# Heads' attention on one core: where the side work of a step stands on VectorE, ScalarE and GpSimd

## The chip, the cores and the metric

The kernel runs on one core of a Trainium2 chip. The time is that of the device for one execution in microseconds (us), the median over runs. Engines are called as in the profile: PE (TensorE, matmuls), DVE (VectorE), ACT (ScalarE), POOL (GpSimd), SP (SyncE, which only issues DMAs here). Each engine works through its own instruction stream in the order in which the program wrote it; semaphores order the engines among each other.

## The reference

32 batches of 128 tokens with 128 features pass through a graph attention (four rounds), then through a block with ordinary attention of 16 heads, a layer norm, a mixture of eight experts and a second layer norm. The change lies in the second block:

```python
attn_out = _mha(x, in_proj_w, in_proj_b, out_proj_w, out_proj_b)   # 16 heads of 8
x = _layernorm(x + attn_out, ln1_g, ln1_b)
gp = softmax(xt @ w_group + b_group);  g_idx = argmax(gp);  g_prob = max(gp)
ep_sel = softmax(expert logits of group g_idx);  e_prob = max(ep_sel)
h = relu(xt @ w1[e] + b1[e]);  y = h @ w2[e] + b2[e]
x = _layernorm(x + g_prob * e_prob * y, ln2_g, ln2_b)
```

Each token goes to one expert. So the kernel has to choose the expert of each token, give it a place among the tokens of that expert, and scatter its row to that place in memory, before tiles of one expert are read back and multiplied.

## The kernel before

The program has three parts: the graph attention up to about 290 us, the heads' attention from there to about 510 us, and the experts to the end. The change is in the second part, a software pipeline over `u in FLOW` (u = -2 to 32) that PE, DVE, ACT and POOL each walk in their own order. A step u handles one batch; four batches (b = u % 4 = 0, 1, 2, 3) make a group. `group(u, back)` gives the group that is `back` groups away, so `nxt` and `later` are coming groups whose queries and keys are prepared now, and `norm` is the group that finished its attention two groups ago and is normalised and routed now (from u = 8 on).

The main chain of a step is:
- PE writes the turned scores of batch u into the four banks of ST (`turned_scores`, L1067) and adds the negated row maxima (L1072). It also makes the plain scores of batch u + 2 in SC (`scores`, L1054).
- ACT makes the exponentials (`exponentials`, L2065, two halves).
- DVE takes the row maxima of batch u + 2 (`row_tops`, L1548, two halves). POOL splits them into three bfloat16 parts (`top_parts`, L713 to L719, four small operations), PE turns these (L1080), and ACT copies them out (`tops_turned`, L2078) for the next step's L1072.
- PE weighs the values with the exponentials of batch u - 1 (`weigh`, L1091); ACT copies that out (`outputs_out`, L2072); PE turns it (L1100); DVE divides by the sums (`normalise`, L1560 and L1563); PE turns it again (L1105); ACT copies it (`heads_turned`, L2084); PE projects it (`residual`, L1111 and L1112); DVE copies that out with its bias (`residual_out`, L1573) and takes statistics (`norm1_stats`, L1579).

PE may begin L1067 of a step only when DVE has copied the residual out, and, one step after b = 1, when DVE has copied out the values of the next group (`value_out`, L1537). It may begin `weigh` only when the first half of the row maxima of batch u + 2 is done.

The side work of a group is spread over its four steps:
- POOL: at b = 0 the inverse standard deviation (`norm1_power`, L652) and three masked key copies (`mask_keys`, L692), at b = 1 a fourth and two masked query copies (`mask_queries`, L700), at b = 2 the rows to be scattered (`rows_x1`, `rows_x`: L665, L668, L658), at b = 3 three of the four scatters (L684, an indirect DMA that POOL issues), the fourth at the next b = 1.
- ACT: at b = 1 the normalised rows (`norm1_out`, L2091, four activations), at b = 2 the gate's exponentials (`gate_exps`, L2097 and L2098) and the other two masked query copies (`mask_queries`, L2057). Each step but b = 1 has one copy of a projection: `query_out`, `cond_out` (L2043), `key_out`.
- DVE: `norm1_logits` (L1619 `shift`, L1621 `lgr`) and a chain of 21 small operations, `route`, called links 0 to 20: links 0 to 5 choose the group of experts (`lg`, `gm`, `dg`, `pick`, `sm`, `oh`, L1635 to L1646), 6 to 11 the expert, 12 the ranks from PE, 13 to 20 the slot (`slot_i`, L1670), the weight (`den`, L1676) and the counts.

Of the kernel before, what the change touches and what calls it, by code (L numbers as in the profile page):

```python
# [16 lines left out]
GB = 4  # L17
# [93 lines left out]
def build(nc, x, xT, adj, mask, weights, rowvecs, consts, ids, w1, w2, b2, out):  # L111
# [3 lines left out]
    with ExitStack() as ctx:  # L115
# [405 lines left out]
        def _(pool):  # L521
# [153 lines left out]
            def scatter(p, b):  # L675

                if b + 1 < GB:
                    row_id(p, b + 1)
                if b == 0:
                    pool.wait_ge(S("route_chain"), p * ROUTE + SLOT_LINK)  # L680
                    pool.wait_ge(S(early(p, "row_x")), nth(p))
                    pool.wait_ge(S("row_x1"), p + 1).then_inc(S("passed"), 1)
                pool.wait_ge(S("row_ids"), p * GB + b + 1)
                pool.indirect_dma_start(sorted_rows, bass.IndirectOffsetOnAxis(ap=slot_i[:, p % 2, b:b + 1], axis=0),  # L684
                                        rows[:, p % 2, b, :], None, bounds_check=DUMMY - 1, oob_is_err=False)\
                    .then_inc(S(f"scattered{p % 2}"), 16)
# [9 lines left out]
            def mask_queries(g):  # L696

                pool.wait_ge(S("query_ready"), g + 1)
                for i in (0, 1):
                    pool.tensor_tensor(q_m[:, g % 2, i, :], q_s[:, g % 2, :],  # L700
                                       C("hmask")[:, i:i + 1].broadcast_to([128, GT]), ALU.mult)\
                        .then_inc(S("qm_pool"), 1)
# [19 lines left out]
            for u in FLOW:  # L722
                nxt, b, more = group(u, 1)
                norm, _, normed = group(u, -2)
                if b == 0 and normed:
                    norm1_power(norm)
                if b == 0 and more and nxt > 0:
                    mask_keys(nxt, (0, 1, 2))
                if u == GB - 1:
                    pool.wait_ge(S("padded"), 16 * (EXPERTS + 1))  # L730
                if b == 1 and more and nxt > 0:
                    mask_keys(nxt, (3,))
                    mask_queries(nxt)
                if b == 2 and normed:
                    rows_x1(norm)
                    rows_x(norm)
                    row_id(norm, 0)
                if u == B - 2:
                    for n in range(GB):
                        scatter(norm, n)  # L740
                elif b == 3 and normed and u < B - 2:
                    scatter(norm, 0)
                if batch(u + LEAD):
                    top_parts(u + LEAD)
                if b == 3 and normed and u < B - 2:
                    scatter(norm, 1)
                    scatter(norm, 2)
                if b == 1 and GB * 3 < u < B:
                    scatter(norm - 1, 3)

# [580 lines left out]
        def _(dve):  # L1331
# [459 lines left out]
            for u in FLOW:  # L1791
                nxt, b, more = group(u, 1)
                done, _, whole = group(u, -1)
                norm, _, normed = group(u, -2)
                if batch(u + LEAD):
                    row_tops(u + LEAD)
                if u == -1:
                    gate_centred()
                if u == 0:
                    gate_folded()  # L1800
                if b == 0 and normed and u < B:
                    norm1_logits(norm)
                    route(norm, range(0, 2))
                if u > B - 1 - LEAD:
                    normalise(u - 2)
                    if b == 2 and normed:
                        route(norm, range(12, 13))
                    residual_out(u - 4)
                else:
                    if batch(u - 4):  # L1810
                        residual_out(u - 4)
                    if b == 1 and more and nxt > 0:
                        value_out(nxt, Y0)
                    if b == 2 and normed:
                        if norm == COUNTED - 1:
                            first_counts()
                        route(norm, range(12, 13))
                    if batch(u - 2):
                        normalise(u - 2)
                if batch(u - 4):  # L1820
                    norm1_stats(u - 4)
                if u == B:
                    norm1_logits(norm)
                    route(norm, range(0, 2))
                if b == 0 and normed:
                    route(norm, range(2, 6))
                if b == 1 and normed:
                    route(norm, range(6, 12))
                if b == 2 and normed:
                    route(norm, range(13, ROUTE))  # L1830
                if b == 3 and whole:
                    norm1_variance(done)
                if u == B - GB - 1:
                    first_full()
                    first_ends()
                if u == B - GB:
                    first_rows()
                if u == B - 1:
                    rows_x(G - 2)
                    first_taken()  # L1840
# [68 lines left out]
        def _(act):  # L1909
# [141 lines left out]
                act.wait_ge(S("key_mm"), g + 1)  # L2051
                act.activation(k_s[:, g % 2, :], src, ACT.Identity, bias=bias("ik")).then_inc(S("key_ready"), 1)

            def mask_queries(g):
                act.wait_ge(S("query_ready"), g + 1)
                for i in (2, 3):
                    act.activation(q_m[:, g % 2, i, :], q_s[:, g % 2, :], ACT.Copy, scale=C("hmask")[:, i:i + 1])\  # L2057
                        .then_inc(S("qm_act"), 1)

# [44 lines left out]
            for u in FLOW:  # L2104
                nxt, b, more = group(u, 1)
                later, _, far = group(u, 2)
                norm, _, normed = group(u, -2)
                if batch(u):
                    exponentials(u)
                if b == 0 and more and nxt > 0:  # L2110
                    query_out(nxt, Y0)
                if b == 2 and far and later > 1:
                    cond_out(later, Y0)
                if b == 3 and far and later > 0:
                    key_out(later, Y0)
                if u > B - 1 - LEAD and batch(u + 1):
                    tops_turned(u + 1)
                if batch(u - 1):
                    outputs_out(u - 1)
                if u <= B - 1 - LEAD and batch(u + 1):  # L2120
                    tops_turned(u + 1)
                if batch(u - 3):
                    heads_turned(u - 3)
                if b == 1 and normed:
                    norm1_out(norm)
                if b == 2:
                    if normed:
                        gate_exps(norm)
                    if more and nxt > 0:
                        mask_queries(nxt)  # L2130

            def rest(k):
                if k == 0:
# [102 lines left out]
```

## Time and profile before

| | before |
|---|---|
| median of 3 runs | 604.68 us (603.28 to 604.95) |
| the profiled execution: its own time | 608.48 us |
| the profiled execution: span of its instructions | 606.6 us |
| busy share of the span: PE, DVE, ACT, POOL | 86%, 72%, 65%, 47% |
| busy PE, DVE, ACT, POOL | 520.3, 436.5, 393.5, 285.9 us |
| mean granted TensorE clock | 0.962 |

The span runs from the first to the last instruction. A busy share is an average over three parts with different limits, so no engine's share says what bounds the heads' attention. What does is read from the order in which its engines wait for each other in one group of four steps.

### The profile page before, as it was taken

To read this page: it belongs to the slowest core of one execution; us is meant where nothing else is said; L and a number is where in the kernel's file an instruction comes from. 1 tells how busy PE (TensorE), PEld (TensorE's weight loads), DVE (VectorE), ACT (ScalarE), POOL (GpSimd) and SP (SyncE) were. 2 spreads that over 40 slices of the span, in tenths; PEclk is the share of its full clock that TensorE was granted. 3 is DMA by queue.
4 is the path that set the end of the run, shared out by engine and by line. 5 is a ranking of instruction groups with operands and counts; after the bars stand their busy time and mean duration, and the time that the engine had idled before them with its cause. 6 is when DMAs were issued, how large, how long until landed. Compare 5 with 4: busy or idle time off the path is not lost. (4 is left out here: it accounts for less than half of the span.)

```text
span 606.6 us, 14354 instructions
## 1 busy us (share of the span) xinstructions
PE 520.3 (86%) x4673; PEld 346.0 (57%) x4673; DVE 436.5 (72%) x1177; ACT 393.5 (65%) x1097; POOL 285.9 (47%) x511
## 2 busy tenths in 40 slices
PE   6787889999999999989789988888887777778881
PEld 3565556766666776654445554555544455556661
DVE  3687768888888888867546677776868677966663
ACT  4324678787888878787476666657576564656671
POOL 0663663223232222120534458576767634777565
PEclk9978989999999999999899999999999899889796
DMA  8500799999995000000100000001050105234310
GB/s 340 247 2 3 202 286 278 283 284 280 287 281 157 0 0 0 1 2 0 36 3 1 2 2 29 27 27 38 19 184 19 46 11 153 91 107 116 103 52 10
DMA packets 48534, 60.76 MB, mean 100 GB/s; under 512 B 2488, under 2 KB 45509, under 8 KB 47574
## 3 DMA queue, kind: packets, MB, share of 16 engines
q1 hardware_dynamic: 45686, 53.59, 31.6%
q0 software_dynamic: 2784, 6.37, 3.0%
q8 instruction: 35, 0.57, 0.4%
q14 instruction: 29, 0.24, 0.1%
HBM read 18.30 MB, written 42.10 MB: 100 GB/s over the span
## 5 line engine op out<-in xcount | busy, mean ns | idle before, releaser
L1548 DVE TENSOR_REDUCE nm<-SC 128x8 f32<-128x1024 f32 x64 | 75.3, 1218 | 31.4 <-PE SC L1054 31.2
L1442 DVE TENSOR_REDUCE room_w<-SC 128x512 f32<-128x2048 f32 x32 | 73.3, 2290 | 14.0 <-PE SC L907 14.0
L2065 ACT ACTIVATE room_p<-ST 128x1024 f32<-128x1024 f32 x64 | 61.9, 1021 | 19.1 <-PE ST L1072 19.1
L592 POOL TENSOR_TENSOR spread<-parts,units 128x48 bf16<-128x48 bf16 x32 | 8.8, 275 | 130.6 <-DVE parts L1432 130.6
L1971 ACT ACTIVATE room_w<-room_w,shift 128x128 f32<-128x128 f32 x128 | 50.0, 392 | 16.8 <-DVE shift L1449 16.7
L778 POOL DMA_INDIRECT out<-room_v,id_r x39 | 39.5, 1012 | 21.3 <-DVE room_v L1901 11.6
L2072 ACT ACTIVATE room_w<-SC 128x512 f32<-128x512 f32 x32 | 19.2, 599 | 45.4 <-PE SC L1091 41.0
L1962 ACT ACTIVATE room_w<-ST,cv 128x128 f32<-128x128 f32 x128 | 36.7, 368 | 15.7 <-PE ST L922 15.5
L684 POOL DMA_INDIRECT sorted_rows<-room_w,slot_i x32 | 33.0, 1031 | 24.0 <-issue 18.0
L713 POOL CAST room_w<-nm 128x16 bf16<-128x16 f32 x32 | 8.2, 258 | 75.3 <-DVE nm L1548 75.3
L922 PEld LDWEIGHTS ST<-room_w 128*128 128x128 f32 x256 | 33.1, 192 | 16.9 <-issue 16.2
L1067 PE MATMUL ST<-room_v,room_w 32*128 32x512 f32 x256 | 37.3, 651 | 6.4 <-issue 4.7
L1980 ACT ACTIVATE room_w<-room_w,inv 128x128 f32<-128x128 f32 x128 | 41.1, 409 | 1.2 <-DVE inv L1454 1.2
L619 POOL TENSOR_TENSOR ctx_t<-room_w 128x512 f32<-128x512 f32 x24 | 30.9, 1288 | 21.1 <-PE SC L907 21.1
L876 PE MATMUL ST<-room_w 128*128 128x136 f32 x256 | 37.3, 291 | 3.9 <-ACT turned L1988 2.2
L1091 PE MATMUL SC<-room_p,room_w 128*32 128x128 f32 x1024 | 35.4, 280 | 3.2 <-DVE nm L1548 2.2
L876 PEld LDWEIGHTS ST<-room_w 128*128 128x128 f32 x256 | 34.2, 200 | 6.3 <-issue 3.3
L922 PE MATMUL ST<-room_w 128*128 128x128 f32 x256 | 34.3, 277 | 3.6 <-issue 3.6
L1054 PE MATMUL SC<-room_v,room_w 32*128 32x512 f32 x256 | 34.6, 604 | 0.0
L938 PE MATMUL ST<-room_w,w 128*128 128x512 f32 x64 | 32.9, 595 | 0.8 <-ACT room_w L1962 0.8
L1091 PEld LDWEIGHTS SC<-room_p,room_w 128*32 128x32 f32 x1024 | 26.6, 111 | 10.0 <-DVE nm L1548 3.4
L692 POOL TENSOR_TENSOR room_v<-room_w,cst 128x512 f32<-128x512 f32 x28 | 28.5, 1034 | 0.0
(297 smaller groups left out, 1405.6 us busy)
## 6 DMA issues: line engine op xcount, KB each, us to landing
sorted_rows<-w SPq DMA_DIRECT2D x8, 4290.0 KB, 40.7
room_v<-sorted_rows SPq DMA_DIRECT2D x39, 130.0 KB
x_t<-xT SPq DMA_DIRECT2D x2, 1024.0 KB, 8.1
ctx_t<-adj SPq DMA_DIRECT2D x1, 2048.0 KB, 16.9
room_w<-x SPq DMA_DIRECT2D x8, 256.0 KB, 2.8
room_w<-mask SPq DMA_DIRECT2D x1, 1536.0 KB
w<-weights SPq DMA_DIRECT2D x1, 1228.0 KB, 8.5
x_t<-w SPq DMA_DIRECT2D x1, 1032.0 KB, 4.9
```

Of the source, the lines that this page charges most:

```text
L778: pool.indirect_dma_start(out, bass.IndirectOffsetOnAxis(ap=id_r[:, t % RING:t % RING + 1], axis=0), fin[:, t % OUTS, :], None, bounds_che ...
L876: mm = pe.matmul(V[:, b, 0:D + QK], plpc[:, g % 2, b * N:(b + 1) * N], w_v[:, g % 2, b, 1, :], start=opens(s) and b in (0, 3), stop=not op ...
L922: mm = pe.matmul(M[:, b, :], v_s[:, g % 4, b, :], prob_t[:, b, :], start=True, stop=True)
L1054: mm = pe.matmul(SC[:, r, :], q_s[at, g % 2, b * N:(b + 1) * N], k_m[at, g % 2, :, b * N:(b + 1) * N], start=True, stop=True)
L1067: pe.matmul(ST[:, r, :], k_s[at, g % 2, b * N:(b + 1) * N], q_m[at, g % 2, :, b * N:(b + 1) * N], start=True, stop=False)
L1091: mm = pe.matmul(OT[STRIP * j:STRIP * (j + 1), i * N:(i + 1) * N], v_a[:, g % 2, b, at:at + STRIP], ex[:, v % 2, j, i * N:(i + 1) * N], st ...
L1442: dve.tensor_reduce(logit[:, :, :], SC[:, :, :].rearrange("p b (i m) -> p b m i", i=TYPES), AX_X, ALU.max)\
L1548: dve.tensor_reduce(nm[:, v % 2, 2 * PER_R * pair:2 * PER_R * (pair + 1)], SC[:, 2 * pair:2 * pair + 2, :].rearrange("p r (i n) -> p (r i) ...
L1962: op = act.activation(msg_s[:, b * N:(b + 1) * N], M[:, b, :], ACT.Copy, scale=scale)
L1971: op = act.activation(expo[:, b, :], leaky[:, b, :], ACT.Exp, bias=shift[:, b:b + 1], accum_out=total[:, b:b + 1])
L1980: op = act.activation(prob[:, b, :], expo[:, b, :], ACT.Copy, scale=inv[:, b:b + 1])
L2065: act.activation(ex[:, v % 2, 2 * pair:2 * pair + 2, :], ST[:, 2 * pair:2 * pair + 2, :], ACT.Exp)\
```

## The change

No operation is added, removed or resized. On three engines some of the side work takes another place inside its step:
- ACT: `norm1_out` (b = 1) and `gate_exps` (b = 2) stand directly behind the exponentials of their step, not at its end. The two masked query copies are split: one directly behind the exponentials at b = 2, one at b = 3; both stood at the end of b = 2.
- DVE: `norm1_logits` and links 0 and 1 stood at b = 0 between the row maxima and the residual copy. They now stand behind the statistics of the step, with links 2 to 5.
- POOL: `top_parts` stands ahead of the rows at b = 2 and ahead of all three scatters at b = 3. It stood behind the rows, and between the first scatter and the other two.

```diff
@@ gpsimd, for u in FLOW
+                if batch(u + LEAD):
+                    top_parts(u + LEAD)
                 if b == 2 and normed:
                     rows_x1(norm)
                     rows_x(norm)
...
                 elif b == 3 and normed and u < B - 2:
-                    scatter(norm, 0)
-                if batch(u + LEAD):
-                    top_parts(u + LEAD)
-                if b == 3 and normed and u < B - 2:
-                    scatter(norm, 1)
-                    scatter(norm, 2)
+                    for n in range(GB - 1):
+                        scatter(norm, n)
@@ vector, for u in FLOW
-                if b == 0 and normed and u < B:
-                    norm1_logits(norm)
-                    route(norm, range(0, 2))
                 if u > B - 1 - LEAD:
                     normalise(u - 2)
...
                 if batch(u - 4):
                     norm1_stats(u - 4)
-                if u == B:
+                if b == 0 and normed:
                     norm1_logits(norm)
-                    route(norm, range(0, 2))
-                if b == 0 and normed:
-                    route(norm, range(2, 6))
+                    route(norm, range(0, 6))
@@ scalar
-            def mask_queries(g):
+            def mask_queries(g, heads):
                 act.wait_ge(S("query_ready"), g + 1)
-                for i in (2, 3):
+                for i in heads:
...
                 if batch(u):
                     exponentials(u)
+                if b == 1 and normed:
+                    norm1_out(norm)
+                if b == 2 and normed:
+                    gate_exps(norm)
+                if b >= 2 and more and nxt > 0:
+                    mask_queries(nxt, (b,))
                 if b == 0 and more and nxt > 0:
                     query_out(nxt, Y0)
...
                 if batch(u - 3):
                     heads_turned(u - 3)
-                if b == 1 and normed:
-                    norm1_out(norm)
-                if b == 2:
-                    if normed:
-                        gate_exps(norm)
-                    if more and nxt > 0:
-                        mask_queries(nxt)
```

## Rows read from the trace of the kernel before

**Rows 1.** The page's head: span and instructions.
```profile
span 606.6 us, 14354 instructions
```
**Rows 2.** Timeline of ACT, u = 16 to 20: start, duration, line, operation [idle before].
```profile
398.59 1.94 ACT L2065 ACTIVATE room_p<-ST 128x1024 f32<-128x1024 f32 x2 [0.63 <-PE ST L1072]
...
405.62 1.94 ACT L2065 ACTIVATE room_p<-ST 128x1024 f32<-128x1024 f32 x2 [1.60 <-PE ST L1072]
409.88 0.60 ACT L2072 ACTIVATE room_w<-SC 128x512 f32<-128x512 f32 x1 [2.32 <-PE SC L1091]
...
411.31 1.65 ACT L2091 ACTIVATE room_w<-room_w,shift,rstd 128x128 f32<-128x128 f32 x4
412.86 1.92 ACT L2065 ACTIVATE room_p<-ST 128x1024 f32<-128x1024 f32 x2
415.94 0.69 ACT L2043 ACTIVATE room_w<-ST,w 128x512 f32<-128x512 f32 x1 [1.16 <-PE ST L1026]
...
419.30 1.33 ACT L2057 ACTIVATE room_v<-room_w,cst 128x512 f32<-128x512 f32 x2
420.53 1.93 ACT L2065 ACTIVATE room_p<-ST 128x1024 f32<-128x1024 f32 x2
...
426.56 1.94 ACT L2065 ACTIVATE room_p<-ST 128x1024 f32<-128x1024 f32 x2 [0.63 <-PE ST L1072]
```
**Rows 3.** Timeline of PE, u = 18 to 20.
```profile
410.89 1.14 PE L1067 MATMUL ST<-room_v,room_w 32*128 32x512 f32 x8 [0.22 <-DVE room_w L1537]
...
418.39 1.14 PE L1067 MATMUL ST<-room_v,room_w 32*128 32x512 f32 x8
...
423.18 1.08 PE L1091 MATMUL SC<-room_p,room_w 128*32 128x128 f32 x32
...
425.12 1.14 PE L1067 MATMUL ST<-room_v,room_w 32*128 32x512 f32 x8
```
**Rows 4.** Timeline of DVE at b = 0 and 1, and behind the statistics at b = 3.
```profile
401.98 1.31 DVE L1619 SCALAR_TENSOR_TENSOR shift<-mv,rstd 128x4 f32<-128x4 f32 x1
...
406.72 0.76 DVE L1646 TENSOR_TENSOR oh<-pick,sm 128x16 f32<-128x16 f32 x1
407.40 2.34 DVE L1548 TENSOR_REDUCE nm<-SC 128x8 f32<-128x1024 f32 x2
...
425.81 0.38 DVE L1584 BATCH_NORM_AGGREGATE mv<-stats 128x2 f32<-128x6 f32 x4
```
**Rows 5.** Timeline of POOL, u = 16 to 19.
```profile
399.21 1.06 POOL L652 TENSOR_TENSOR rstd<-ve,cst 128x4 f32<-128x4 f32 x1
400.24 3.02 POOL L692 TENSOR_TENSOR room_v<-room_w,cst 128x512 f32<-128x512 f32 x3
...
405.41 2.04 POOL L700 TENSOR_TENSOR room_v<-room_w,cst 128x512 f32<-128x512 f32 x2
...
415.61 1.27 POOL L658 TENSOR_TENSOR room_w<-room_w,rowv 128x512 f32<-128x512 f32 x1
...
424.83 1.01 POOL L684 DMA_INDIRECT sorted_rows<-room_w,slot_i  x1 [0.37 <-POOL room_w L672]
...
426.20 0.98 POOL L684 DMA_INDIRECT sorted_rows<-room_w,slot_i  x1 [0.16 <-issue]
```
**Rows 6.** Timeline of DVE from b = 2 into b = 3.
```profile
419.16 0.17 DVE L1670 CAST slot_i<-slot 128x4 int32<-128x4 f32 x1
...
420.71 2.35 DVE L1548 TENSOR_REDUCE nm<-SC 128x8 f32<-128x1024 f32 x2
```
**Rows 7.** Timeline of POOL and DVE at u = 30, the last group's b = 2.
```profile
500.04 1.26 POOL L658 TENSOR_TENSOR room_w<-room_w,rowv 128x512 f32<-128x512 f32 x1
...
500.78 0.55 DVE L1670 CAST slot_i<-slot 128x4 int32<-128x4 f32 x1
```
**Rows 8.** Timeline of DVE at u = 32, where POOL has no large operation.
```profile
510.00 0.15 DVE L1619 SCALAR_TENSOR_TENSOR shift<-mv,rstd 128x4 f32<-128x4 f32 x1
...
511.37 0.17 DVE L1646 TENSOR_TENSOR oh<-pick,sm 128x16 f32<-128x16 f32 x1
```

## Prediction

> **What bounds the kernel now.** I read the busy shares first; with the busiest engine at 86% they name no bound, and the span of 606.6 us [rows 1] has three parts of which the change touches one. So I went to the timeline of ACT in that part, where each step shows as one pair of exponentials. Write E16 for the start of the exponentials of step 16, and so on. A group takes E20 − E16 = 426.56 − 398.59 = 27.97 us [rows 2], in four unequal steps: b0 to b1 7.03, b1 to b2 7.24, b2 to b3 7.67, b3 to b0 6.03. The last one is the undisturbed loop: ACT idles only 0.63 us before it, for PE. So the other three hold 1.0, 1.2 and 1.6 us that something costs; the reader is to ask, step by step, what.
>
> The timeline of PE shows how a step starts when ACT is free: L1067 at 425.12, exponentials at 426.56, 1.44 us later [rows 2, 3]. At b1 to b2 L1067 stands at 410.89 and had waited for DVE's value copy [rows 3]. So with ACT free E18 would be 412.33; it is 412.86 because the normalised rows (411.31, 1.65 us) sit in front [rows 2]. ACT therefore holds only 0.53 of that step; the rest is DVE's. At b2 to b3 L1067 stands at 418.39, so E19 could be 419.83; the masked copies (419.30, 1.33 us) make it 420.53 [rows 2, 3]. ACT holds 0.70, and the rest of the 1.6 is PE's own larger work in that step.
>
> The timeline of DVE shows the remainder. At b0 `shift`, four elements wide, takes 1.31 us from 401.98 and ends at 403.29; POOL's three key masks end at 403.26 [rows 4, 5]. `oh` takes 0.76 and ends at 407.48; POOL's query masks end at 407.45 [rows 4, 5]. With POOL quiet the same two take 0.15 and 0.17 [rows 8]. So an operation of DVE that reads two tensors from SBUF and meets a large operation of POOL ends when that one ends. Row maxima, which read PSUM, don't: at 407.40 they run 2.34 us for two [rows 4]. Because `shift` stands ahead of the residual copy, PE's next L1067 is late; because `oh` is late, the next row maxima start at 407.40, and everything up to the value copy is late.
>
> **The change part by part.** ACT. `norm1_out` moves into the idle 2.32 us that stand ahead of `outputs_out` at b1 [rows 2]: 1.65 us, hidden, worth the 0.53. At b2 the gate's exponentials and one mask (two operations of some 0.2 us, and half of 1.33, together 0.9) go into the 1.16 us ahead of `cond_out` [rows 2]; hidden by PE's projection. At b3 the other mask (0.7) stands ahead of `key_out`, which no L1067 waits for until 1.44 us before the next exponentials; hidden. Without their cover these three would cost up to 0.5, 0.9 and 0.7. So the step b2 to b3 becomes 418.39 + 1.44 − 412.86 = 6.97. `tops_turned` and `outputs_out`, queued behind `norm1_out`, wait for PE anyway.
>
> POOL at b2 and b3. `top_parts` now goes first and waits for the row maxima, with the rows queued behind it. PE needs the parts a step later, so this gains nothing. But the rows, three operations of 1.27 us ending at 416.88 before [rows 5], move: row maxima start some 1.1 after E18 and take 2.35, four small operations take 1.2, so the rows stand at E18 + 4.7 to 8.5. There DVE has links 13 to 20. `slot_i`, at E18 + 6.30 [rows 2, 6], meets the second row operation and ends at 7.3, not 6.5; `den` then meets the third and ends at 8.55. That `slot_i` can be held this way shows at u = 30: 0.55 us, ending at 501.33 with the row operation that ends at 501.30, against 0.17 [rows 6, 7]. Behind `den` stand four small operations, 0.85 us; the row maxima of b3 then start at E18 + 9.40, where they stood at 420.71 − 412.86 = 7.85 [rows 2, 6]. `weigh` needs their first half, 1.2 us: 10.65. It would stand 423.18 − 420.53 = 2.65 behind E19 [rows 2, 3], at 6.97 + 2.65 = 9.62. So 1.03 is lost again: E20 = E18 + 6.97 + 6.03 + 1.03 = 14.03, against 13.70. This half of the group loses 0.33. If the meeting costs nothing it gains 0.70.
>
> POOL into b0. Three scatters instead of two follow the row maxima at b3: one pitch more, 426.20 − 424.83 = 1.37 [rows 5]. The last scatter ended at 427.18, 6.47 behind the start of the row maxima at 420.71; now 7.84 behind, at E18 + 17.24 = E20 + 3.2. Then the power, 1.03, and the three masks from E20 + 4.25 to 7.3, four small parts of 1.15, the fourth mask from 8.4, the query masks to 11.5 (spacing from [rows 5]). The keys are needed some 12 behind E20; no queue of POOL becomes late.
>
> DVE at b0. Residual copy and `normalise` now come first, so L1067 is not late and b0 to b1 becomes 6.03. Routing starts behind the statistics, as the aggregation did at b3: 425.81 − 420.53 = 5.28 [rows 2, 4], a little less without its wait, 5.2. Alone it would take 511.54 − 510.00 = 1.54 [rows 8] and end at 6.8, ahead of the next row maxima at 6.03 + 1.1 = 7.1: hidden. Under the masks, `shift` ends with the second mask at 6.3, `lgr` or `lg` with the third at 7.3, and the five or six that are left, 0.21 apart, end at 8.2 to 8.5: just as the fourth mask begins at 8.4. I take 8.40. From the row maxima to L1067 is 410.89 − 407.40 = 3.49 [rows 3, 4], and 1.44 to the exponentials: E18 = E16 + 8.40 + 4.93 = 13.33, against 14.27. A gain of 0.94; the bounds are 2.2 with no meeting at all (two steps of 6.03) and −0.1 if `oh` too waits for a mask, 1.05 later.
>
> The rule that speaks against the change is in the Trainium skill, SBUF — State Buffer, "SBUF: two separate sides": VectorE and GpSimd share a pair of SBUF ports, whichever starts first holds it for its whole instruction, and the other is blocked. The ends of `shift` and `oh` agree. Taken strictly it also lets POOL's small part operations hold DVE; what that would give is the slower rival.
>
> The sum. Groups of steps 12 to 23, three of them: 0.94 − 0.33 = 0.6 each, 1.8. Group 8 to 11 has no scatters ahead of its masks, so they stand earlier and routing meets all of the last three: one mask more, 0.94 − 1.0, and −0.33: −0.4. Group 24 to 27 gains 0.94; in its second half row maxima late and masks gone cancel, 0. The two groups ahead of the first norm have only the masks to win, bounded by 0 and 0.70 each: 0.4 each, 0.8. The last group has no masks on POOL and gives back what `norm1_out` held, 0.53: 0.5. Together 3.6 to 3.7 us. The experts' part follows the end of attention and shifts with it. The profiled execution took 608.48 us and would take 604.8; on the median of 604.68 that is 601.0, and 601.0 is my forecast.
>
> **The rivals.** *All disturbances go.* If POOL and DVE don't meet, a group takes 6.03 × 3 + 6.97 = 25.1: 2.9 us less in four groups, about 2.1 in the first of the norms, 1.3 elsewhere: some 15 us, 590. For it speaks that all three causes in [rows 2] are addressed; against it that the masks, 6 us of POOL, cannot leave b0. *One of the two meetings only.* Without that at b2, 3.7 + 4 × 1.03 = 7.8: 597. Without that at b0, about 11: 593.5. *The last link is caught.* If `oh` issues after E16 + 8.4, it ends with the fourth mask at 9.45, the group's first half gains nothing and 0.44 is lost per group: 605.2, no change. *Slower.* If DVE's chain runs 0.2 us later still, or POOL's parts 0.2 shorter, `pick` is caught too and `oh` waits for the next mask: row maxima at 10.45, E18 = E16 + 15.4, a loss of 1.1 + 0.33 in three groups, 1.1 in the next, 0.4 in the first, less 1.3 elsewhere: 609. Its place is b0, its price one mask of 1.05, and it decides at 0.2 to 0.4 us, less than I can place POOL. By the strict reading of the port rule each of `lg`, `dg` and `pick` would also wait for a small part operation, which is enough to get there.
>
> **How the numbers follow.** About 0.3% (1.8 us) is what a measurement here can tell from no change. Forecast 0.45, one meeting only 0.14, all go 0.06, last link caught 0.22, slower 0.13. Part of the forecast's own case (590 aside, 599 to 603.5) falls within 0.3%. So faster 0.60, same 0.26, slower 0.14. The range from 593.5 (one meeting) to 606 (last link caught) leaves out the outer two. The likeliest case's own range is 599 to 603.5.
>
> **What would show it.** In the changed profile: normalised rows directly behind the exponentials with no later start of the next pair; b0 to b1 at 6.0; b2 to b3 at 7.0; b3 to b0 grown to about 7.1 with PE's `weigh` waiting for row maxima; `slot_i` and `den` long at b2, `shift` and one of `lgr` and `lg` long at b0; row maxima of b1 8.4 behind the exponentials of b0. I am wrong if POOL's rows or masks stand elsewhere than placed here, if DVE gets in between two masks, or if `oh` is caught.

## The result and the profile after

The changed kernel takes 612.51 us (median of 10 runs, 610.51 to 619.97) where the kernel before takes 606.05 in the same comparison (10 runs, 601.53 to 609.88): 1.0113 of before, 95% interval 1.0067 to 1.0159. It is slower by about 1.1%; the forecast was 601.0 us, faster by 0.6%. Ratios and their intervals are taken over the fast runs alone and are not the quotients of the medians beside them. The profiled execution took 616.13 us; its span and its mean granted clock are

```profile
core 0: 614.3 us, clock 0.949
```

against a span of 606.6 [rows 1]. Read the steps first. This is ACT's timeline of the same group as in [rows 2] (start, duration, line, operation, idle before with its releaser):

```profile
393.28 1.94 ACT L2058 ACTIVATE room_p<-ST 128x1024 f32<-128x1024 f32 x2 [0.62 <-PE ST L1070]
...
399.33 1.94 ACT L2058 ACTIVATE room_p<-ST 128x1024 f32<-128x1024 f32 x2 [0.62 <-PE ST L1070]
401.16 1.65 ACT L2084 ACTIVATE room_w<-room_w,shift,rstd 128x128 f32<-128x128 f32 x4
...
409.13 1.94 ACT L2058 ACTIVATE room_p<-ST 128x1024 f32<-128x1024 f32 x2 [1.57 <-PE ST L1070]
...
416.12 1.94 ACT L2058 ACTIVATE room_p<-ST 128x1024 f32<-128x1024 f32 x2 [0.62 <-PE ST L1070]
...
422.88 1.94 ACT L2058 ACTIVATE room_p<-ST 128x1024 f32<-128x1024 f32 x2 [0.63 <-PE ST L1070]
```

The differences of the starts, beside the forecast and the kernel before:

| step | before | forecast | after |
|---|---|---|---|
| b0 to b1 | 7.03 | 6.03 | 6.05 |
| b1 to b2 | 7.24 | 7.30 | 9.80 |
| b2 to b3 | 7.67 | 6.97 | 6.99 |
| b3 to b0 | 6.03 | 7.06 | 6.76 |
| group | 27.97 | 27.36 | 29.60 |

Three steps came within 0.3 us of the forecast, and ACT's normalised rows at 401.16 no longer hold the next exponentials. The whole miss inside attention is one step. VectorE's side of it (answers to [rows 4, 6]), with POOL's (answers to [rows 5]):

```profile
397.67 3.02 POOL L692 TENSOR_TENSOR room_v<-room_w,cst 128x512 f32<-128x512 f32 x3
398.45 2.26 DVE L1617 SCALAR_TENSOR_TENSOR shift<-mv,rstd 128x4 f32<-128x4 f32 x1
...
401.88 1.04 POOL L692 TENSOR_TENSOR room_v<-room_w,cst 128x512 f32<-128x512 f32 x1
401.94 1.02 DVE L1644 TENSOR_TENSOR oh<-pick,sm 128x16 f32<-128x16 f32 x1
402.88 2.34 DVE L1546 TENSOR_REDUCE nm<-SC 128x8 f32<-128x1024 f32 x2
...
414.92 1.27 POOL L668 TENSOR_TENSOR room_w<-room_w,rowv 128x512 f32<-128x512 f32 x1
415.45 0.77 DVE L1668 CAST slot_i<-slot 128x4 int32<-128x4 f32 x1
416.15 1.27 POOL L658 TENSOR_TENSOR room_w<-room_w,rowv 128x512 f32<-128x512 f32 x1
416.46 0.97 DVE L1674 SCALAR_TENSOR_TENSOR den<-ee,gs 128x4 f32<-128x4 f32 x1
```

The three masks run from 397.67 to 400.69. `shift` issues into the first of them and ends at 400.71, with the third. `oh` then issues 0.06 us behind the recorded start of the fourth mask and ends with that one, so the row maxima start at 402.88, which is E16 + 9.60 (forecast 8.40). `slot_i` and `den` at b2 are held just as forecast.

PE's side answers to [rows 3]: the `weigh` products and the turned scores, in the group of u = 16 and in that of u = 20.

```profile
404.14 1.08 PE L1089 MATMUL SC<-room_p,room_w 128*32 128x128 f32 x32 [2.07 <-DVE nm L1546]
...
406.84 1.98 PE L1065 MATMUL ST<-room_v,room_w 32*128 32x512 f32 x8
...
433.69 1.08 PE L1089 MATMUL SC<-room_p,room_w 128*32 128x128 f32 x32 [2.03 <-DVE nm L1546]
...
435.92 1.14 PE L1065 MATMUL ST<-room_v,room_w 32*128 32x512 f32 x8 [0.22 <-DVE room_w L1535]
```

PE stands idle 2.07 us for the late row maxima. After that the same turned scores take 1.98 us in one group and 1.14 in the other. The windows (length, busy time of PE, its weight loads, DVE, ACT and POOL with counts, granted clock, DMA share, GB/s) tell why:

```profile
399.00:403.00 4.00, 2.77 (x28) 1.72 (x20) 3.79 (x9) 3.47 (x6) 3.78 (x8) 1.00 0.00 0
403.00:407.00 4.00, 2.86 (x45) 2.38 (x45) 3.78 (x10) 0.81 (x2) 2.94 (x7) 0.77 0.00 0
407.00:410.00 3.00, 2.89 (x20) 0.91 (x20) 1.14 (x7) 1.43 (x3) 1.06 (x1) 0.74 0.13 47
```

The granted clock is full up to 403 and 0.77 and 0.74 after it: part of that stretch went at 1.2 in place of 2.4 GHz. This happened in the groups of u = 12, 16 and 24 (b1 to b2 10.12, 9.80, 9.84) and not in that of u = 20 (8.44).

Behind attention there is a second loss. From E31, the last exponentials, to the first scatter of the output 31.03 us pass before (501.88 to 532.91) and 34.43 after (500.07 to 534.50). In the changed kernel DVE stands still there, for something that the trace calls remote:

```profile
500.30 0.17 DVE L1683 CAST cs_h<-cs 128x8 bf16<-128x8 f32 x1
504.34 0.26 DVE L1558 RECIPROCAL rden<-SC 128x16 f32<-128x16 f32 x1 [3.87 <-remote]
```

In the kernel before it is ACT that has such a wait at this place, and DVE has none:

```profile
508.87 0.60 ACT L2072 ACTIVATE room_w<-SC 128x512 f32<-128x512 f32 x1 [4.39 <-remote]
```

From E0 to E31 the two profiled executions take 208.82 and 211.92 us, 3.1 more. That is a balance: from E8 on, where the routing stands, the changed kernel takes 5.65 us more, and ahead of E8 it takes 2.55 less. Most of the 2.55 is not the change's. The profiled execution of the kernel before takes 24.80 us from E0 to E4, where dve_alone and pool_alone (below), which leave ACT's order as it was, take 23.10, and its granted clock was 0.64 for a part of it:

```profile
296.00:300.00 4.00, 3.40 (x24) 1.53 (x24) 0.50 (x3) 1.31 (x2) 3.37 (x7) 0.64 0.00 0
```

In dve_alone the clock is 1.00 in these steps. So 3.1 and the 3.4 us of the way to the first scatter come to 6.5, the difference of the two medians, but in part by chance. The stretches ahead of E0 (293.06 and 288.15) and behind the first scatter (73.7 and 79.8) differ too, but they spread as much between executions of kernels that do the same there: E0 stands at 288.1 to 293.2 in the fourteen profiles of this case, the rest takes 73.4 to 79.8.

### The profile page after: what moved, and what is told of

Read it like the earlier page. It is cut to its first block and busy times, and to the rows that moved or that the text cites. A ratio compares the mean times of both kernels' runs of the same rounds, so it can differ in the third digit from the quotient of the medians.

```text
span 614.3 us, 14354 instructions
## 1 busy us (share of the span) xinstructions
PE 524.2 (85%) x4673; PEld 348.7 (57%) x4673; DVE 444.9 (72%) x1177; ACT 394.5 (64%) x1097; POOL 286.4 (47%) x511
## 5 line engine op out<-in xcount | busy, mean ns | idle before, releaser
L1089 PE MATMUL SC<-room_p,room_w 128*32 128x128 f32 x1024 | 37.0, 288 | 17.8 <-DVE nm L1546 13.7
L920 PEld LDWEIGHTS ST<-room_w 128*128 128x128 f32 x256 | 33.1, 191 | 16.9 <-issue 16.2
L1089 PEld LDWEIGHTS SC<-room_p,room_w 128*32 128x32 f32 x1024 | 27.9, 114 | 24.9 <-DVE nm L1546 16.2
L874 PE MATMUL ST<-room_w 128*128 128x136 f32 x256 | 35.5, 282 | 3.1 <-POOL room_w L566 1.5
L874 PEld LDWEIGHTS ST<-room_w 128*128 128x128 f32 x256 | 32.4, 192 | 5.3 <-issue 5.3
L1052 PE MATMUL SC<-room_v,room_w 32*128 32x512 f32 x256 | 33.8, 595 | 0.0
L936 PE MATMUL ST<-room_w,w 128*128 128x512 f32 x64 | 32.9, 595 | 0.8 <-ACT room_w L1955 0.8
```

The source lines that it names most:

```text
L874: mm = pe.matmul(V[:, b, 0:D + QK], plpc[:, g % 2, b * N:(b + 1) * N], w_v[:, g % 2, b, 1, :], start=opens(s) and b in (0, 3), stop=not op ...
L920: mm = pe.matmul(M[:, b, :], v_s[:, g % 4, b, :], prob_t[:, b, :], start=True, stop=True)
L1052: mm = pe.matmul(SC[:, r, :], q_s[at, g % 2, b * N:(b + 1) * N], k_m[at, g % 2, :, b * N:(b + 1) * N], start=True, stop=True)
L1089: mm = pe.matmul(OT[STRIP * j:STRIP * (j + 1), i * N:(i + 1) * N], v_a[:, g % 2, b, at:at + STRIP], ex[:, v % 2, j, i * N:(i + 1) * N], st ...
```

## The experiments

Twelve kernels ran, each compared with runs of the kernel before on the same chip. "Group" is E20 − E16 of the profiled execution. The first four were chosen by the theory that POOL's order is what costs (P), against ScalarE's moves (S) or VectorE's order (D).

| kernel | us | ratio to before, 95% interval | group |
|---|---|---|---|
| act_alone | 610.95 | 1.0095 (1.0061 to 1.0129) | 28.18 |
| dve_alone | 606.35 | 1.0016 (0.9979 to 1.0053) | 27.94 |
| pool_alone | 615.69 | 1.0196 (1.0141 to 1.0252) | 30.90 |
| act_dve | 600.85 | 0.9918 (0.9877 to 0.9959) | 26.23 |
| fill | 608.97 | 1.0052 (1.0020 to 1.0084) | 28.29 |
| masks_wait | 600.36 | 0.9882 (0.9832 to 0.9932) | 26.02 |
| masks_gap | 603.71 | 0.9945 (0.9910 to 0.9979) | 26.91 |
| rows_only | 604.37 | 0.9965 (0.9934 to 0.9997) | 26.76 |
| scatters_only | 612.48 | 1.0095 (1.0059 to 1.0131) | 27.75 |
| ad_tail | 603.15 | 0.9936 (0.9898 to 0.9974) | 26.23 |
| ad_wait30 | 600.02 | 0.9867 (0.9815 to 0.9919) | 26.22 |
| ad_waits | 590.61 | 0.9743 (0.9696 to 0.9790) | 25.17 |

**One part at a time.** act_alone is the diff's ScalarE part on the kernel before, dve_alone its VectorE part, pool_alone its POOL part; act_dve is the changed kernel with this POOL part undone:

```diff
-                if batch(u + LEAD):
-                    top_parts(u + LEAD)
                 if b == 2 and normed:
                     rows_x1(norm)
...
                 elif b == 3 and normed and u < B - 2:
-                    for n in range(GB - 1):
-                        scatter(norm, n)
+                    scatter(norm, 0)
+                if batch(u + LEAD):
+                    top_parts(u + LEAD)
+                if b == 3 and normed and u < B - 2:
+                    scatter(norm, 1)
+                    scatter(norm, 2)
```

> ScalarE's part of the change alone; POOL and DVE in the order of before. Theory P (POOL's new order is what costs): normalised rows and masks go into ACT's idle time, 0.53 us less at b1 to b2 and 0.70 less at b2 to b3, some 6 us in all, ratio to before about 0.99; slot_i and den short, shift 1.3 us as before. Rival S (ScalarE's side work ahead of the copies is what costs): slower than before, 1.005 to 1.01.

> VectorE's part alone; POOL and ACT in the order of before. Theory P: b0 to b1 goes from 7.03 to 6.03, but dg, pick and oh then meet the fourth key mask and the two query masks, row maxima of b1 start 8.9 behind the exponentials of b0 as before (8.81), so the two steps together stay at 14.2 and the time is the same, ratio 0.997 to 1.003. Rival D (VectorE's new order is what costs): slower by about 1%, with b0 to b2 at 15 to 16 us.

> POOL's part alone; DVE and ACT in the order of before. Theory P: the power ends about 1 us later than the row maxima of b0, shift then waits for all three key masks with the residual copy behind it, so b0 to b1 grows from 7.0 to over 9 us, b3 to b0 to 6.4; slower than the whole change, ratio 1.015 to 1.03. Rival D: about the same as before, 1.00.

> The whole change without POOL's part. Theory P: as ScalarE's part alone, ratio about 0.99; b0 to b2 13.8 us, b2 to b3 7.0, b3 to b0 6.03, slot_i and den short. Rival D: as slow as the whole change, 1.01, with b0 to b2 at 15 to 16 us.

POOL's part alone costs 2.0%, the rest without it wins 0.8%: theory P by the end time. In pool_alone the power and the masks come so late that `shift`, which in that order stands ahead of the residual copy, meets all three:

```profile
399.20 3.02 POOL L692 TENSOR_TENSOR room_v<-room_w,cst 128x512 f32<-128x512 f32 x3
399.27 2.99 DVE L1617 SCALAR_TENSOR_TENSOR shift<-mv,rstd 128x4 f32<-128x4 f32 x1 [0.34 <-POOL rstd L652]
```

act_alone missed: 1.0095 where P said 0.99. It has the number of S, but its steps show no loss to ACT. b1 to b2 falls to 6.73, as the earlier normalised rows should give; but the masks now start 2.35 behind E16, not 1.65, and hold `shift` for 2.06 us, so b0 to b1 goes from 7.03 to 7.72; and its way from E31 to the first scatter is the longer one, 34.4 us. dve_alone changes nothing on balance: b0 to b1 6.04, b1 to b2 8.20, since `oh` still ends with the query masks.

**Is it the clock?** fill adds to the changed kernel, in the step b1 of each of five groups, six matrix products that nobody reads, so that PE stands idle for less of the step b1 to b2.

```diff
                 if batch(u - 4):
                     residual(u - 4)
+                if b == 1 and normed and more:
+                    warm(ST[:, 3, :], 6)
                 if batch(u + LEAD):
```

> The changed kernel with six matrix products of no use added at b = 1, ahead of PE's wait for the row maxima (they fill ST's fourth bank, which nobody reads then; the result is the same). Theory C (part of the loss is TensorE's clock, which falls because PE waits 2.07 to 2.47 us for the row maxima): the granted clock stays near 1.00 after the wait, b1 to b2 is about 8.4 us in the groups of u = 12, 16 and 24, where it is 9.8 to 10.1 in the changed kernel, as it is already in the group of u = 20; some 4 us less in all, so 607 to 609 us, 1.003 to 1.006 of before. Rival (the slow turned scores of 1.98 us are an effect of something else, such as the reads of the masks): b1 to b2 stays at 9.8 to 10.1 and the ratio at 1.010 to 1.016.

PE's timeline, then the windows over the same place:

```profile
403.75 1.46 PE L1210 MATMUL ST<-ones_h,before_h 128*128 128x512 bf16 x6
406.02 1.08 PE L1089 MATMUL SC<-room_p,room_w 128*32 128x128 f32 x32 [0.81 <-DVE nm L1549]
...
408.24 1.14 PE L1065 MATMUL ST<-room_v,room_w 32*128 32x512 f32 x8 [0.22 <-DVE room_w L1538]
```

```profile
404.00:407.00 3.00, 2.19 (x38) 1.18 (x36) 3.00 (x3) 0.65 (x2) 2.80 (x3) 1.00 0.02 5
407.00:411.00 4.00, 3.48 (x34) 1.97 (x31) 3.15 (x16) 2.68 (x5) 2.08 (x5) 1.00 0.09 31
```

The row maxima stand where they stood, E16 + 9.61, but the clock stays at 1.00 and the turned scores take 1.14. b1 to b2 is 8.90, 8.50, 8.50 and 8.54 in the four groups, and E0 to E31 takes 207.67 us for 211.92. Theory C held: 4.2 us of the loss are the clock. At full clock the late row maxima cost little: from E8 to E31 fill takes 159.95 us, the kernel before 158.54. The time, 1.0052, is in the expected range.

**Is it the masks?** masks_wait keeps everything that the change moves, but POOL takes its parts first at b0, waits for `oh`, and then masks all four keys; the query masks wait for `nd`, the last link of b = 1.

```diff
-                if b == 0 and more and nxt > 0:
-                    mask_keys(nxt, (0, 1, 2))
...
-                if b == 1 and more and nxt > 0:
-                    mask_keys(nxt, (3,))
-                    mask_queries(nxt)
                 if batch(u + LEAD):
                     top_parts(u + LEAD)
+                if b == 0 and more and nxt > 0:
+                    if normed:
+                        pool.wait_ge(S("route_chain"), norm * ROUTE + 6)
+                    mask_keys(nxt, (0, 1, 2, 3))
...
+                if b == 1 and more and nxt > 0:
+                    if normed:
+                        pool.wait_ge(S("route_chain"), norm * ROUTE + DIFF_LINK)
+                    mask_queries(nxt)
```

> The changed kernel with the meeting at b0 taken away and nothing else undone: POOL takes the parts of the row maxima first, then waits for the link oh (VectorE's sixth) and only then masks the four key masks; the query masks wait for the link nd of b = 1. Rows and scatters stay where the change put them. Theory M (the changed kernel is slow because shift and oh stand behind POOL's masks): shift and oh take 0.2 us each, b1 to b2 falls from 9.8 to 6.1 to 6.6 us, b2 to b3 and b3 to b0 stay at 6.1 to 7.0 and 6.7, PE's clock stays full; some 3.5 us in each of five groups, so 593 to 597 us, 0.978 to 0.985 of before. Rival W (what costs is how late POOL's results come, not whom they hold): the masks now come some 2.5 us later than in the changed kernel, the scores of the next group wait for them, and b1 to b2 stays at 9 or more, ratio 1.01 or above.

```profile
399.10 0.14 DVE L1620 SCALAR_TENSOR_TENSOR shift<-mv,rstd 128x4 f32<-128x4 f32 x1
...
400.47 0.17 DVE L1647 TENSOR_TENSOR oh<-pick,sm 128x16 f32<-128x16 f32 x1
400.72 4.04 POOL L692 TENSOR_TENSOR room_v<-room_w,cst 128x512 f32<-128x512 f32 x4 [1.16 <-DVE oh L1647]
```

`shift` takes 0.14, `oh` 0.17, and b1 to b2 is 6.04 or 6.05 in the groups of u = 16, 20 and 24 (6.92 in that of u = 12, where the first scatter issued late and `shift` waited 1.94 us for the power behind it). The four key masks end 10.8 us behind E16, 1.2 later than in the changed kernel, the query masks 4 later, and b1 to b2 grows by nothing for it: rival W falls. The time, 600.36, is some 3 us above the range; the way from E31 to the first scatter is 33.8 us here, 2.8 more than before, which the expectation did not reckon with.

**Why all three masks?** masks_gap adds to the changed kernel nothing but a wait of POOL for its own last mask, ahead of the second and of the third.

```diff
                 for i in heads:
+                    if i in (1, 2):
+                        pool.wait_ge(S("km_ready"), PER_R * g + i)
                     pool.tensor_tensor(k_m[:, g % 2, i, :], k_s[:, g % 2, :],
```

> The changed kernel with a wait of POOL on its own last mask ahead of the second and the third key mask of b0, so that they don't follow each other without a gap. Theory G (VectorE's shift is held over all three masks only because POOL goes from one into the next without a gap): shift is let in at the first gap and takes 0.4 to 1.3 us for 2.26, some later links are held for one mask each, oh takes 0.2, the row maxima start about 0.8 us sooner, b1 to b2 falls from 9.8 to 8.3 to 9.0 us, 606 to 610 us, 1.000 to 1.007 of before. Rival (a waiting operation of VectorE is not let in until POOL's stretch is over, gap or not): shift takes 2.3 to 2.6 us, oh is caught again, and the time is that of the changed kernel or above.

```profile
395.28 3.27 POOL L694 TENSOR_TENSOR room_v<-room_w,cst 128x512 f32<-128x512 f32 x3
396.06 0.29 DVE L1619 SCALAR_TENSOR_TENSOR shift<-mv,rstd 128x4 f32<-128x4 f32 x1
...
396.50 1.00 DVE L1635 TENSOR_TENSOR lg<-lgr,rowv 128x48 f32<-128x48 f32 x1
...
397.74 0.85 DVE L1639 TENSOR_TENSOR dg<-lg,gm 128x16 f32<-128x16 f32 x1
...
399.03 0.17 DVE L1646 TENSOR_TENSOR oh<-pick,sm 128x16 f32<-128x16 f32 x1
399.65 1.04 POOL L694 TENSOR_TENSOR room_v<-room_w,cst 128x512 f32<-128x512 f32 x1
```

The three masks take 3.27 us for 3.02, some 0.12 more for each of the two waits. That is enough. `shift` ends at 396.35 with the first mask, `lg` with the second, `dg` with the third, `oh` is through 0.45 us ahead of the fourth, and the row maxima start at E16 + 8.23 for 9.60. b1 to b2 is 7.11. Theory G held in its mechanism and was too cautious in its numbers: it had 8.3 to 9.0 us and 1.000 to 1.007, and the ratio goes from 1.0113 to 0.9945. A quarter of a microsecond more on POOL in each group turned a loss of 1.1% into a gain of 0.55%.

**Which half of POOL's part?** On act_dve, rows_only moves only the rows behind the parts at b2, scatters_only puts only the three scatters behind the parts at b3 (the hunks of the diff, one each).

> ScalarE's and VectorE's parts of the change, and of POOL's part only the rows: they stand behind the parts of the row maxima at b2. The scatters stay as before. Theory M: the rows now spare ev and nd and catch slot_i and den instead: b2 to b3 6.99 us for 7.69, b3 to b0 6.76 for 6.05, so the group stays at 26.2 us and the time at 599 to 603 us, 0.988 to 0.995 of before. Rival (the rows' move is what made the changed kernel slow): b1 to b2 at 8 or more, 610 us.

> ScalarE's and VectorE's parts of the change, and of POOL's part only the scatters: all three stand behind the parts at b3, which brings rstd and the masks of b0 some 2.6 us earlier against VectorE. The rows stay as before. Theory M: the masks meet shift and oh as in the changed kernel: b1 to b2 9.8 us (8.4 where the clock stays full), b2 to b3 7.69, b3 to b0 6.05, some 29.6 us in a group, 612 to 617 us, 1.010 to 1.018 of before. Rival: b1 to b2 at 6.4 to 7.3 and about 601 us.

The first line is `shift` in rows_only, the second in scatters_only:

```profile
398.05 0.75 DVE L1619 SCALAR_TENSOR_TENSOR shift<-mv,rstd 128x4 f32<-128x4 f32 x1
```

```profile
400.90 1.76 DVE L1617 SCALAR_TENSOR_TENSOR shift<-mv,rstd 128x4 f32<-128x4 f32 x1
```

| E16 + | masks start | three masks end | `shift` ends | row maxima |
|---|---|---|---|---|
| act_dve | 2.35 | 5.37 | 5.40 | 7.56 |
| rows_only | 2.87 | 5.90 | 5.92 | 8.08 |
| scatters_only | 3.88 | 6.90 | 6.93 | 9.08 |
| after | 4.39 | 7.41 | 7.43 | 9.60 |

The later the masks, the later `shift` ends, one for one, and the row maxima follow some 2.16 behind, since `oh` meets the fourth mask in all four. The scatters move the masks by 1.5 us, the rows by 0.5; together they make 2.0. rows_only is not the exchange without loss that was expected: b1 to b2 grows from 6.42 to 6.96 and the time is 604.37, a little above the range. scatters_only has the expected time (612.48, at the lower end), but not by the expected steps: b1 to b2 is 8.0 at full clock in three groups and 9.66 in one, the group of u = 16 takes 27.75 us and not 29.6, and E0 to E31 takes 208.23, no more than the 208.82 of before. What is longer there is the way from E31 to the first scatter, 34.5 us.

**What is left in act_dve?** ad_waits puts two waits on POOL into act_dve: the fourth mask waits for `oh`, the rows for `nd`. The diff is against act_dve.

```diff
                 if b == 1 and more and nxt > 0:
+                    if normed:
+                        pool.wait_ge(S("route_chain"), norm * ROUTE + 6)
                     mask_keys(nxt, (3,))
...
                 if b == 2 and normed:
+                    pool.wait_ge(S("route_chain"), norm * ROUTE + DIFF_LINK)
                     rows_x1(norm)
```

> ScalarE's and VectorE's parts of the change, with POOL in the order of before, and two waits on POOL: the fourth key mask waits for oh, and the rows at b2 wait for nd. No work is added. Theory M (what is left to gain in that version are three VectorE operations held by POOL: oh 1.01 us, ev 1.95 and nd 1.11): they take 0.2 each, b1 to b2 goes from 6.4 to 6.05 us and b2 to b3 from 7.69 to 6.1; 2 us in each of five groups, so 589 to 593 us, 0.972 to 0.979 of before. Rival (the rows only move on to the next small operations, slot_i and den, and stop there): b2 to b3 stays above 7.3 us, and the ratio at 0.985 to 0.992.

In act_dve the earlier normalised rows let POOL's rows start early enough to meet two links of b1:

```profile
401.53 1.95 DVE L1655 SCALAR_TENSOR_TENSOR ev<-de,sm 128x4 f32<-128x4 f32 x1
402.17 1.28 POOL L665 TENSOR_TENSOR room_w<-room_w,rowv 128x512 f32<-128x512 f32 x1
403.53 1.30 POOL L668 TENSOR_TENSOR room_w<-room_w,rowv 128x512 f32<-128x512 f32 x1
403.74 1.11 DVE L1660 SCALAR_TENSOR_TENSOR nd<-de 128x4 f32<-128x4 f32 x1
```

In ad_waits they don't:

```profile
392.93 0.17 DVE L1649 TENSOR_TENSOR oh<-pick,sm 128x16 f32<-128x16 f32 x1
...
398.19 0.16 DVE L1658 SCALAR_TENSOR_TENSOR ev<-de,sm 128x4 f32<-128x4 f32 x1
...
398.61 0.16 DVE L1663 SCALAR_TENSOR_TENSOR nd<-de 128x4 f32<-128x4 f32 x1
398.98 1.28 POOL L665 TENSOR_TENSOR room_w<-room_w,rowv 128x512 f32<-128x512 f32 x1
```

The group is 25.17 us: three steps of 6.04 to 6.09, and 6.99 for b2 to b3, where the expectation had 6.1; its time was in the range all the same. 590.61 us, 2.6% below the kernel before, is the best time of the case, with the operations of the kernel before and two waits more on POOL. The prediction had put its rival of no disturbance at 25.1 us and 590.

**Why does the way behind E31 grow?** The versions above with ScalarE's part, save ad_waits, have E30 to E31 at 5.5 us or more (4.61 before; 4.62 in ad_waits) and 33.8 to 34.6 us from E31 to the first scatter (31.0 before and in ad_waits). ad_tail changes act_dve for the gate's exponentials of u = 30:

```diff
-                if b == 2 and normed:
+                if b == 2 and normed and u < B - 2:
                     gate_exps(norm)
...
                 if batch(u - 3):
                     heads_turned(u - 3)
+                if u == B - 2:
+                    gate_exps(norm)
```

> ScalarE's and VectorE's parts of the change, with POOL in the order of before, and at u = 30 alone the gate's exponentials at the end of ScalarE's step again. Theory T (the part after attention got longer by 3 to 5 us in every version with ScalarE's part because those exponentials, now ahead of the turned maxima, wait for nd at u = 30): E30 to E31 goes from 5.57 to 4.6 us, and from E31 to the end from 109.6 to 105 or 106 us, so 595 to 597 us, 0.982 to 0.986 of before. Rival (VectorE's stall of 3.9 us after E31 comes from something else in ScalarE's part, or from when E31 falls): E31 to the end stays at 109 to 110, and 600 us, 0.989 to 0.992.

Theory T fell: E30 to E31 stays at 5.54 us, the first scatter comes 32.9 behind E31, and the end 109.3. ad_wait30 changes act_dve for POOL's rows of u = 30:

```diff
+                if u == B - 2:
+                    pool.wait_ge(S("route_chain"), norm * ROUTE + DIFF_LINK)
                 if b == 2 and normed:
                     rows_x1(norm)
```

> ScalarE's and VectorE's parts of the change with POOL in the order of before and one wait, at u = 30 alone: POOL's rows wait for nd. Theory H (the later E31 and the longer way from there to the first scatter of the output come from POOL's rows, which hold VectorE's last routing links at u = 29 and 30): E30 to E31 is 4.6 us for 5.57, the first scatter of the output 31.0 us after E31 for 34.1, about 4 us less in all, 595 to 598 us, 0.982 to 0.987 of before. Rival (the 31.0 of the kernel with waits at every group came from somewhere else): E31 to the first scatter stays at 33 to 34.5 us and the time at 600 to 602.

In the kernel before, POOL's first row operation of u = 30 waits for ACT's normalised rows; DVE's link `oh_h` is through by then (496.42, 0.19 us). In the changed kernel `oh_h` (second line) is held until the first row operation ends, and `nd` behind it until the second does:

```profile
497.47 1.26 POOL L665 TENSOR_TENSOR room_w<-room_w,rowv 128x512 f32<-128x512 f32 x1 [1.01 <-ACT room_w L2091]
```

```profile
494.47 1.95 DVE L1655 TENSOR_TENSOR oh_h<-cst,ev 128x32 bf16<-128x32 f32 x1
```

`oh_h` takes 1.97 in act_dve and 1.95 in ad_tail. The same link, POOL's rows, E31 and ACT's next wait in ad_wait30:

```profile
486.00 0.19 DVE L1659 TENSOR_TENSOR oh_h<-cst,ev 128x32 bf16<-128x32 f32 x1
486.61 1.29 POOL L665 TENSOR_TENSOR room_w<-room_w,rowv 128x512 f32<-128x512 f32 x1
...
490.68 1.94 ACT L2062 ACTIVATE room_p<-ST 128x1024 f32<-128x1024 f32 x2 [1.34 <-PE ST L1074]
...
498.06 0.60 ACT L2069 ACTIVATE room_w<-SC 128x512 f32<-128x512 f32 x1 [4.79 <-remote]
```

E30 to E31 is 4.62, the first scatter stands 31.12 behind E31, and the long remote wait is ACT's again, as in the kernel before: H held in the trace. In the end time, 600.02 against act_dve's 600.85 (ratios 0.9867 and 0.9918, intervals overlapping), the 4 us are not shown: behind the first scatter this profiled execution took 79.6 us and act_dve's 75.5.

## Why the prediction was wrong, step by step

**ACT (right).** The three moves are hidden where it said: b2 to b3 6.99 for 6.97, no start held by the normalised rows.

**POOL at b2 and b3 (right in mechanism).** `slot_i` and `den` are held, 0.77 and 0.97 us; b3 to b0 became 6.76 for 7.06, so the term for that loss was 0.3 us too large.

**POOL into b0 (right).** The masks stand at E16 + 4.39 for 4.25, the fourth at 8.60 for 8.4, `shift` issues at 5.17 for 5.2.

**DVE at b0 (wrong: here it failed).** "Under the masks, `shift` ends with the second mask at 6.3, `lgr` or `lg` with the third at 7.3." `shift` ended with the third, at 7.43. The prediction took it that a waiting operation gets in between two masks of POOL. (Its list of signs has "if DVE gets in between two masks" as a sign of being wrong, against its own sequence.) It doesn't while POOL goes from one into the next; with a wait of some 0.12 us ahead of the second and the third it does, and then one operation is held for each mask, much as the prediction had it: row maxima at 8.23 for 8.40, and 0.9945 of before where the forecast is 0.994. That the ratios agree so well is luck, as masks_gap also has the longer way behind E31 (34.5 us), which the prediction lacked. Everything behind `shift` came 1.1 us later, so `oh` issued 0.06 us behind the recorded start of the fourth mask and was caught, the rival of the last link, which had the row maxima at 9.45 (9.60 measured) and the time at 605.2.

By the Trainium skill, SBUF — State Buffer, "SBUF: two separate sides", whichever of the two starts first has the shared pair for its whole instruction. The rows agree on how each hold ends: `shift`, `oh`, `ev`, `nd` and `slot_i` end within 0.06 us of the end of a POOL operation. On who started first the recorded starts disagree for `ev` and `oh_h` (last section). The strict reading that the prediction added, that POOL's small parts hold DVE too, is not borne out: in the changed kernel the links between `shift` and `oh` run beside the parts at 0.17 to 0.21 us each.

**PE behind the row maxima (not in the prediction).** It took L1067 to follow the row maxima by 3.49 us, and the exponentials by 1.44 more, whatever had gone before. After an idle time of 2.07 to 2.47 us the granted clock fell in three of four groups, and from the row maxima to the exponentials it took 6.25 us in the group of u = 16; where the clock stayed full, at u = 20, it took the 4.93 of the prediction. fill puts the clock's share at some 4.2 us over attention.

**Behind attention (wrong).** "The experts' part follows the end of attention and shifts with it." It grew by 3.4 us up to the first scatter. The prediction let the last group give back only the 0.53 of `norm1_out`; it did not ask what the earlier normalised rows release. They release POOL's rows, which at u = 29 and 30 meet DVE's last links; ad_wait30 shows that the later E31 and the long DVE wait go when that meeting goes (from 3.87 us in the changed kernel to 1.63). What the remote wait is, and why it falls on DVE in one case and on ACT in the other, stays open.

**The sum.** The forecast was a gain of 3.7 us. From E8 to E31, by the runs, the change loses 1.4 at full clock (fill) and 4.2 by the clock; behind attention it loses 3.4; ahead of E8 it gains about 0.85 of its own (the prediction had 0.8 there). That makes a loss of some 8.2 us, where the medians differ by 6.5; the stretches ahead of E0 and behind the first scatter vary by several us from one execution to the next, so the rest is not accounted for. Of the rivals, the last link caught (605.2) describes what happened at b0: row maxima at 9.45, measured 9.60. The slower case (609) came nearer in time by luck: it had `pick` caught by the fourth mask and row maxima at 10.45, and neither of the two costs that made the kernel slower than before, the clock and the way behind attention.

## What to carry to other kernels

Where VectorE's small operations on SBUF must run beside large ones of POOL, count how long POOL's unbroken run of operations lasts, not how long one of them is, and try to let POOL wait for the end of the short chain: here POOL's work was not missed, and two such waits took act_dve from 0.9918 to 0.9743 of before. Before an operation is moved earlier, list what waits for its result on the other engines, and look what those operations will stand beside. A stall that leaves TensorE idle can also cost through its clock: here waits of some 2.1 us cost 1.3 more in two groups and nothing more in a third.

## What the runs showed of the hardware

- VectorE's waiting operation was not let in between operations of POOL that followed each other without a gap: `shift` was held for 2.26 and 2.60 us in the changed kernel (u = 16 and 12) and for 2.99 in pool_alone, over masks of 1.0 each. With two waits of some 0.12 us between the masks (masks_gap), `shift` ended with the first mask and `lg` with the second.
- An operation of VectorE can be held although POOL's is recorded as starting later: `ev` issued at 401.53 in act_dve and `oh_h` at 494.47 in the changed kernel, each 0.6 us ahead of the recorded start of POOL's first row operation, and both ended with it. A scatter of POOL was running when they issued, but a scatter alone held nothing (next point). POOL's spans are rough, so the true start of the row operation may lie earlier; that is not shown.
- POOL's indirect scatters did not hold VectorE: five links of 0.16 to 0.19 us ran beside that of 406.98 to 408.05 in the changed kernel.
- At the same place in the step TensorE's granted clock fell after 2.47, 2.07 and 2.09 us of idle time (u = 12, 16 and 24) and not after 2.03 (u = 20), too close for the idle time alone to settle it. With fill's products in the gap it stayed at 1.00 in all four groups.
